# First-layer attention probabilities by products of stacked queries and keys

## The edit

In the first layer, the probabilities are no longer scaled by POOL nor transposed by PE. The scores are still computed as before, and their row maxima and the sums of their exponentials are taken as before, in a single work tile. From the maxima and sums ACT and POOL form the negative logarithm of each row's sum of exponentials (a guess from the bits of the sum, then two correction steps), as a high and a low part; DVE transposes them, and four DMAs place them in two rows of a stacked tile `q_st`, two issued by SyncE and two by ScalarE. The other 96 rows of `q_st` hold a head's high, low and again high queries: POOL issues eight DMAs of 64 KB for each head group, SyncE the ninth. `k_st` holds the keys' high, high and low parts, loaded by SyncE in six DMAs for each batch, and two rows of ones. One matmul of 98 rows by 77 keys and 512 columns for each head then gives the logarithms of the probabilities with the keys by rows, and ACT takes the exponential where it copied before. The lag of this step is 5 slots (4 before) and that of the values 7 (6 before); the second layer keeps its own. Some first loads are issued later, and the `x` loads of a first-layer half move by one slot.

```diff
@@ constants of attention_block
-    PV_LAG = (6, 8)
+    T_LAG = (5, 4)
+    PV_LAG = (7, 8)
+    STACK = 3 * D + 2
+    KS_PARTS = ((0, 3), (3, G))
@@ helpers
+        def load_key_stack(sp, m, part):
+            g0, g1 = KS_PARTS[part]
+            for r, hl in enumerate((0, 0, 1)):
+                src = keys[0].rearrange("g (h d) e b l -> d (g h) e b l", d=D)[:, HG * g0:HG * g1, hl, m]
+                dst = k_st[r * D:(r + 1) * D, g0:g1].rearrange("p g (h l) -> p (g h) l", l=L)
+                sp.dma_start(dst.bitcast(F32), src).then_inc(ks_in[part], 16)
+        def place_lse(queue, blocks, m, par, g, layer):
+            queue.wait_ge(lseT_done, G * m + g + 1)
+            rows = q_st[3 * D:STACK, (par * G + g) % 2].rearrange("p h (t q r) -> p (h t) q r", t=NT, r=BLK)
+            for q in blocks:
+                queue.dma_start(rows[:, :, q, :].bitcast(F32), pipT[q * BLK:q * BLK + 2]).then_inc(lse_in, 16)
+        def negative_lse(pool, m, par, g, layer):
+            ...
+            for step in range(2):
+                pool.wait_ge(log_exp, 3 * q + 2 + step)
+                tt(log_e, log_e, den[:, b], ALU.mult).then_inc(lse_step, 1)
+                pool.wait_ge(lse_step, 6 * q + 2 * step + 1)
+                tt(log_n, log_n, log_e, ALU.subtract).then_inc(lse_step, 1)
+            ...
+            tt(hi, by_head(row_max[:, b]), by_head(log_n), ALU.add).then_inc(lse_step, 1)
+            tt(log_e, row_max[:, b], log_n, ALU.add).then_inc(lse_step, 1)
+            pool.wait_ge(lse_step, 6 * q + 6)
+            tt(lo, by_head(log_e), hi.bitcast(F32), ALU.subtract).then_inc(lse_done, 1)
+        def stack_again(sp, m, par, g, layer):
+            ring = (par * G + g) % 2
+            sp.wait_ge(qs_hi[ring], stack_count(m, par, g))
+            sp.dma_start(q_st[2 * D:3 * D, ring].bitcast(F32), q_st[0:D, ring].bitcast(F32)).then_inc(qs_again[ring], 16)
+        def stack_from_pool(pool, m, par, g, layer):
+            pool.wait_ge(q_lo, G * m + g + 1)
+            if not (isinstance(m, int) and m == 0 and g < 2):
+                pool.wait_ge(t_ready, 10 * m + 2 * g - 2)
+            if not first(m, g):
+                pool.wait_ge(gate_done, G * m + g)
+            nc.gpsimd.tensor_tensor(gate, gate, gate, ALU.mult).then_inc(gate_done, 1)
+            ring = (par * G + g) % 2
+            for r, landed in enumerate((qs_hi, qs_lo)):
+                for h in range(HG):
+                    pool.dma_start(q_st[r * D:(r + 1) * D, ring, h].bitcast(F32),
+                                   q_hl[h * D:(h + 1) * D, r, g].bitcast(F32)).then_inc(landed[ring], 16)
@@ SyncE, each slot
+                    if cur == 0 and has_prev and slot in (1, 5):
+                        part = slot // 5
+                        sp.wait_ge(t_ready, 10 * n - 4 * (1 - part))
+                        load_key_stack(sp, n, part)
+                    if u := lse_unit(n, par, cur, prev, slot, lag=3):
+                        stack_again(sp, *u)
+                        place_lse(sp, range(0, P // BLK, 2), *u)
@@ GpSimd, each slot
-                    if u := s_unit(*a):
+                    if u := lse_unit(*a, lag=3):
+                        negative_lse(pool, *u)
+                    if u := stack_unit(*a):                      # lag 2, every second slot
+                        stack_from_pool(pool, *u)
+                    if (u := s_unit(*a)) and u[3] == 1:
                         normalise(pool, *u)
@@ ScalarE, each slot
+                    if u := lse_unit(*a, lag=3):
+                        m, mp, g, _ = u
+                        log_guess(m, mp, g)
...
+                    if u := lse_unit(*a, lag=3):
+                        log_step(u[0], u[2])
...
-                        nc.scalar.activation(buf[0:WIN, 2 * hp:2 * hp + 2, :], t_ps[0:WIN], ACT.Copy).then_inc(t_copied, 1)
+                        rows, what = ((L, ACT.Exp), (WIN, ACT.Copy))[layer]
+                        nc.scalar.activation(buf[0:rows, 2 * hp:2 * hp + 2, :], t_ps[0:rows], what,
+                                             bias=log_c[0:rows, 1:2] if layer == 0 else 0.0).then_inc(t_copied, 1)
...
+                    if u := lse_unit(*a, lag=3):
+                        place_lse(nc.scalar, range(1, P // BLK, 2), *u)
@@ VectorE, each slot
-                    if su:
-                        softmax_front(*su)
                     pu = pv_unit(*a)
                     if pu and pu[3] == 0:
                         split_o_lo(*pu)
+                    if su:
+                        softmax_max(*su)
+                    if u := lse_unit(*a, lag=3):
+                        transpose_lse(*u)
+                    if su and su[3] == 0:
+                        softmax_sub(*su)
                     if su and su[3] == 0:
                         key_sums(*su)
-                        key_sums_inverse(*su)
@@ TensorE
+            def log_probs(m, mp, i, layer):
+                g, hp = divmod(i, 2)
+                ring = (mp * G + g) % 2
+                if hp == 0:
+                    pe.wait_ge(qs_lo[ring], stack_count(m, mp, g))
+                    pe.wait_ge(qs_again[ring], again_count(m, mp, g))
+                    pe.wait_ge(lse_in, 16 * (P // BLK) * (G * m + g + 1))
+                    ...
+                for hh in range(2):
+                    h = 2 * hp + hh
+                    mm = nc.tensor.matmul(t_ps[0:L, hh, :], k_st[0:STACK, g, h * L:(h + 1) * L], q_st[0:STACK, ring, h, :],
+                                          start=True, stop=True)
+                mm.then_inc(t_ready, 1)
```

More of the change, by code:

```diff
@@ L19 @@
+import math
 from contextlib import ExitStack
@@ L46 @@
 EPS = 1e-12
+LOG_UNIT = math.log(2.0) / 2 ** 23
+LOG_BIAS = math.log(2.0) * (127 - 0.043)
 WIN = 96
@@ L626, in attention_block @@
         pipT = sb("pipT", [P, HT, BLK])
-        e = sb("e", [P, G, E_ROW])
+        e0 = sb("e0", [P, E_ROW])
+        with ExitStack() as early:
+            q_st = early.enter_context(nc.sbuf_tensor("a_q_st", [P, 2, HG, S], F32R))
+            k_st = early.enter_context(nc.sbuf_tensor("a_k_st", [P, G, GL], F32R))
+        e14 = sb("e14", [P, G - 1, E_ROW])
+        prod = sb("prod", [P, HT, L])
+        e = [e0[:]] + [e14[:, g] for g in range(G - 1)]
         pT = [sb(f"pT{i}", [P, HG, S]) for i in range(2)]
@@ L807, in pair_view, with softmax_cols @@
             g, tp = divmod(i, 2)
-            return e_v[g][:, 2 * tp:2 * tp + 2, :, 0:keys_of(layer)]
+            return e_v[g if layer == 1 else 0][:, 2 * tp:2 * tp + 2, :, 0:keys_of(layer)]
+        def softmax_cols(tile, m, par, i, layer):
+            g, tp = divmod(i, 2)
+            if layer == 1:
+                return tile[:, 0, 0:2 * HG]
+            return tile[:, (par * G + g) % 2, tp * 2 * HG:(tp + 1) * 2 * HG]
         def split_x_lo(pool, n, k, par):
@@ L856, in _, with load_rest @@
             wait_context_stores(sp)
-            for g in range(G):
+            for g in range(3):
                 sp.wait_ge(keys_zeroed, g + 1)
                 load_keys(sp, 0, g, 0)
[L860 to L865, removed]
+            load_key_stack(sp, 0, 0)
+            def load_rest(slot):
+                if slot == 3:
+                    sp.wait_ge(zeroed, 2)
+                    load_values(sp, 0, 0)
+                    sp.wait_ge(keys_zeroed, 4)
+                    load_keys(sp, 0, 3, 0)
+                if slot == 4:
+                    sp.wait_ge(keys_zeroed, G)
+                    load_keys(sp, 0, 4, 0)
+                    load_key_stack(sp, 0, 1)
+                if slot == 5:
+                    load_gram(sp, 0, 0)
+                    for layer in range(2):
+                        sp.dma_start(bias_c[:, layer], bias[layer]).then_inc(small_in, 16)
+                    sp.dma_start(mask_c, mask).then_inc(small_in, 16)
             def half(n, par, cur, prev, nxt):
@@ L1007, in exponentials @@
                                      ACT.Copy).then_inc(att_done, 1)
-                act.wait_ge(rden_done, 10 * m + i)
+                if not first(m - B, i):
+                    act.wait_ge(rden_done, 10 * (m - B) + i)
+                if isinstance(m, int) and m == B and tp == 0 and g in (1, 2):
+                    act.wait_ge(t_ready, 10 * B - (2, 0)[g - 1])
                 for b in range(2):
@@ L1059, in key_sums, with transpose_lse @@
                 dve.wait_ge(exp_done, c)
-                nc.vector.tensor_reduce(den[:, 0, :].rearrange("p (t h) -> p t h", h=HG), pair_view((m, mp, i, layer)),
+                nc.vector.tensor_reduce(softmax_cols(den, m, mp, i, layer).rearrange("p (t h) -> p t h", h=HG), pair_view((m, mp, i, layer)),
                                         AX.X, ALU.add).then_inc(den_done, 1)
             def key_sums_inverse(m, mp, i, layer):
[L1064 to L1072, removed]
+                if not first(m - B, i):
+                    dve.wait_ge(prob_done, 10 * (m - B) + i)
+                dve.wait_ge(exp_done, 10 * m + i + 1)
```

(30 more changed lines are left out.)

129 lines of the change are left out of this document (95 added, 34 removed).

## What the kernel has to compute

```python
q = _split_heads(hidden_states @ Wq.T, H)      # H = 20 heads of D = 32
k = _split_heads(text @ Wk.T, H)               # 77 keys of each batch
v = _split_heads(text @ Wv.T, H)
scores = einsum('bhsd,bhld->bhsl', q, k) * sm_scale
probs = softmax(scores, axis=-1)
out = merge_heads(einsum('bhsl,bhld->bhsd', probs, v)) @ Wo.T + bo + residual
...
# the second layer: 73 text keys and 4 image keys, an image softmax whose logits
# also hold a normalised product of probs_t and the context; then W_out and residual
```

## Where the time went without the edit

| | before |
|---|---|
| time, median of 3 runs (lowest to highest) | 1270.63 us (1269.2 to 1271.7) |
| the profiled execution: its time, its span | 1270.19 us, 1268.4 us |
| PE busy | 1234.4 us (97%) |
| PE weight loads busy | 1029.5 us (81%) |
| DVE busy | 744.2 us (59%) |
| ACT busy | 630.8 us (50%) |
| POOL busy | 445.9 us (35%) |
| granted TensorE clock, of full speed | 0.997 |
| DMA packets, bytes | 105354, 123.08 MB |

### Its profile

How to read it: one execution, slowest core, us unless ns; L and a number is a source line. 1 busy time by engine, 2 the same in 40 slices (tenths; PEclk the granted TensorE clock), 3 DMA queues, 4 the chain that set the end, 5 groups by cost and what they waited for, 6 DMA issues and landing times.

```text
span 1268.4 us, 23618 instructions
## 1 busy us (share of the span) xinstructions
PE 1234.4 (97%) x7742; PEld 1029.5 (81%) x7742; DVE 744.2 (59%) x1363; ACT 630.8 (50%) x2013; POOL 445.9 (35%) x391
## 2 busy tenths in 40 slices
PE   8999998999999999999999999999999999999987
PEld 8999976787778777877788888888888888888865
DVE  4324367666666666665556666666666666666654
ACT  4223425444444444444656656555555555656541
POOL 1200015333232423233344453444435444354341
PEclk9999999999999999999999999999999999999999
DMA  6788622232231313135334231312312122131121
GB/s 234 242 301 294 253 58 52 71 92 81 64 97 55 102 49 108 52 106 154 101 85 132 56 92 42 88 29 57 91 42 89 27 67 81 43 89 28 55 78 43
DMA packets 105354, 123.08 MB, mean 97 GB/s; under 512 B 43579, under 2 KB 69163, under 8 KB 104975
## 3 DMA queue, kind: packets, MB, share of 16 engines
q1 hardware_dynamic: 101551, 104.80, 27.5%
q0 software_dynamic: 3680, 16.78, 3.8%
HBM read 82.95 MB, written 37.26 MB: 95 GB/s over the span
## 4 chain that ended last, share of the span: by engine, by line
PE 88%; DVE 4%; ACT 3%; issue 2%; DMA 1%; POOL 1%; SPq 1%; DVEq 0%; ACTq 0%; POOLq 0%
PE a_proj_ps L1279 39%; PE a_t_ps L1221 10%; PE a_s_ps L1198 10%; PE a_o_ps L1256 6%; PE ups L498 6%; PE ups L495 6%; PE a_t_ps L1237 5%; PE a_g_ps L1237 4%; ACT a_e L1012 2%; PE mps L572 1%; PE a_s_ps L1279 1%; DVE a_o_hl L1038 1%; DVE a_prod L1084 1%; DMA x1T<-a_outs 0%; DVE a_e L1054 0%
## 5 line engine op out<-in xcount | busy, mean ns | idle before, releaser
L822 POOL TENSOR_TENSOR a_e<-a_e,a_den 128x616 f32<-128x616 f32 (+1 forms) x160 | 191.3, 1195 | 586.2 <-DVE a_den L1072 586.1
L1279 PE MATMUL a_proj_ps<-x_hl,wq_hl 128*128 128x512 f32 x1200 | 304.8, 398 | 1.4 <-PEq L139 1.4
L1279 PE MATMUL a_proj_ps<-a_o_hl,wo_hl 128*128 128x512 f32 x1155 | 295.6, 400 | 5.6 <-DVE a_o_hl L1038 5.6
L1279 PEld LDWEIGHTS a_proj_ps<-x_hl,wq_hl 128*128 128x128 f32 x1200 | 216.8, 188 | 59.3 <-issue 15.1
L1279 PEld LDWEIGHTS a_proj_ps<-a_o_hl,wo_hl 128*128 128x128 f32 x1155 | 209.2, 189 | 61.9 <-issue 14.3
L985 ACT ACTIVATE a_pT<-a_t_ps 96x1024 f32<-96x1024 f32 x160 | 163.4, 1022 | 156.9 <-PE a_t_ps L1221 90.1
L1012 ACT ACTIVATE a_e<-a_s_ps,a_row_max 128x73 f32<-128x73 f32 x640 | 194.2, 337 | 0.0
L1198 PE MATMUL a_s_ps<-a_key_bd,a_q_hl 128*128 128x308 f32 x960 | 174.6, 317 | 5.7 <-issue 2.6
L1221 PEld LDWEIGHTS a_t_ps<-a_ident,a_e 128*96 128x96 f32 x1280 | 141.7, 126 | 41.0 <-issue 30.2
L1221 PE MATMUL a_t_ps<-a_ident,a_e 128*96 128x128 f32 x1280 | 167.4, 274 | 2.1 <-ACT a_pT L985 2.1
L1198 PEld LDWEIGHTS a_s_ps<-a_key_bd,a_q_hl 128*128 128x128 f32 x960 | 139.1, 189 | 13.7 <-issue 7.7
(11 more groups left out here) (103 smaller groups left out, 1333.2 us busy)
## 6 DMA issues: line engine op xcount, KB each, us to landing
a_res<-xT SPq DMA_DIRECT2D x40, 256.0 KB, 3.0
x1T<-a_outs SPq DMA_DIRECT2D x40, 256.0 KB, 3.1
a_xraw<-x1T SPq DMA_DIRECT2D x40, 256.0 KB, 2.8
a_xraw<-xT SPq DMA_DIRECT2D x35, 256.0 KB, 2.8
a_res<-x1T SPq DMA_DIRECT2D x35, 256.0 KB, 3.6
outT<-a_outs SPq DMA_DIRECT2D x35, 256.0 KB, 3.1
keys<-kst SPq DMA_DIRECT2D x20, 308.0 KB, 3.4
a_key_bd<-keys SPq DMA_DIRECT2D x320, 19.2 KB, 2.2
```

Source lines behind the costliest of these rows:

```text
L822: nc.gpsimd.tensor_tensor(v, v, r.unsqueeze(3).to_broadcast([P, 2, HG, keys_of(layer)]), ALU.mult).then_inc(prob_done, 1)
L1279: mm = nc.tensor.matmul(bank, w[:, a, k, c * P:(c + 1) * P], rhs[:, b, k, :], start=(k == 0 and a == b == 0), stop=(k == k_of - 1 and a == 1))
```

## Expected

The prediction took PE to bound the kernel where the change acts, in the first layer. From 1270.6 us it took 46 us off PE and gave back 24 us of waits: 1249 us, 8 times in 10 between 1222 and 1280 us.

## Timing with the edit

New time over old: 1.0111, so slower.

The changed kernel takes 1285.35 us (median of 4 runs, 1281.8 to 1287.64) against 1270.35 us (median of 4 runs): a ratio of 1.0111 with a 95% interval of 1.0087 to 1.0136. It is slower by 15 us, 1.1%, and outside the range of the forecast.

The account below looks back on a forecast made before the run.

Parts of the forecast that it names:

- That PE bounds the first layer: First layer, where the change acts: PE is busy for 50.00 of 50 us at full clock, so it sets the pace.
- 46 us off PE: PE, 80 first-layer slots: 640 transposes at 0.132 us go (84.5 us), 160 matmuls at 0.243 us come (38.9 us).
- An issue on POOL costs 0.87 us whatever its size: POOL's query DMAs: issues priced like large loads, 0.87 to 0.90 us each, so eight hold POOL for 7.0 us a group.
- About 0.6 us of waiting for each group, 24 us in all: PE's next scores wait for DVE's subtraction, behind POOL's issues and logarithm: 0.6 us for each of 40 groups, 24 us back.
- ACT's and SyncE's issues fit into their idle time: ACT and SyncE: their added DMA issues fit into idle time; the sum gives them no term.

## Review

### Why the prediction was wrong

**The main cause.** The kernel works in halves, each the work of one batch in ten slots. It is 15 us slower because its first half takes 56.3 us instead of 42.1 us (+14.2 us), while the seven steady first-layer halves together gained only 4.8 us of the 30 us that their matmuls saved. In both places the new work between the row sums and the log products (POOL's issues and logarithm, VectorE's transpose, the issues by SyncE and ScalarE) waits in order on four engines. In steady halves this is shown by undoing it in two ways. Without POOL's eight query transfers for a group each half took 53.2 us instead of about 56.8 us. With VectorE's subtraction ahead of its transpose of the log rows and all log rows issued by SyncE, six of seven took 53.2 us too, and the kernel 1262.1 us. In the first half PE has no output projection to hide this chain. The trace shows its waits there: 8.9 us for ScalarE's exponentials of the log products (4.4 us before for the copies in their place), and 3.5 us for the subtraction (none before). The two longest of the former, 2.55 and 2.86 us, come because ScalarE, ahead of its exponential, waits 3.4 and 2.8 us for a step of POOL's logarithm. No run moved the exponential ahead of the step that waits, so this link is read from the trace and not shown by an edit.

**That PE bounds the first layer: right for the steady halves only.** It was busy for 50.00 of 50 us there. But the first half was taken for one like the others, and is not: PE idled for 5.7 of its 42.1 us already before. In the slots without a projection PE had some 1.9 to 2.9 us of work, and the slots of 2.9 to 3.9 us were ended by waits for ScalarE's copy. The step that failed is this one, that the gain of PE and the 0.6 us of waiting hold for all 40 head groups alike: a head group of two of those slots went from about 7 to 12.3 us. The forecast gives this half 46/8 us less matmul time and 5 x 0.6 us of waiting, so 2.7 us of gain; it lost 14.2 us, 16.9 us of the 36 us by which the forecast missed. By this sum the kernel would have been at about 1268.5 us without that miss, inside the stated range.

**46 us off PE: the direction right, the size too large.** I had divided busy sums by counts: 0.132 us for a transpose, 0.243 us for a matmul of 512 columns. Eight transposes take 0.79 to 0.84 us from their start to the start of what follows them in the trace before, not the 1.06 us of the sum, because the modelled ends of matmuls overlap with what follows. The two new matmuls took 0.46 to 0.53 us, as sized. (The six score matmuls behind them also give way sooner, after 0.85 instead of 0.93 us.) Undisturbed, as without POOL's transfers of queries, a half takes 53.2 us against about 57.4: 4.2 us a half, 0.42 us a slot against the 0.57 us forecast, or 34 us for eight halves. So 46 us was 12 us too much.

**An issue on POOL costs 0.87 us whatever its size: wrong.** It took 0.50 us for 64 KB, 3.97 us for eight. The Trainium skill (DMA: Bandwidth & Descriptors, "Anatomy of one DMA — SWDGE (gpsimd) path") has descriptor generation as a small cost that varies; between 0.50 us for these and 0.85 to 0.93 us for most loads of 1.3 to 1.6 MB, this case's traces agree.

**About 0.6 us of waiting for each group, 24 us in all: right in mechanism and size for the steady halves.** Against the same kernel without POOL's query transfers they lost 397.4 - 372.2 = 25.2 us in 35 groups, 0.72 us each, and the chain was the one forecast: issues ahead of the logarithm on POOL, VectorE's subtraction behind it, PE's scores behind that. With the subtraction put first alone the kernel took 1268.6 us. The size is in part luck, as it rested on issues of 0.87 us and they took 0.50 us. The cheaper issues did not shorten the wait, because the wait is not only POOL's work: its low part of x waits for ScalarE's high part (77.0 us of waits between 240 and 620 us), which stands behind ScalarE's wait for the transposed log rows.

**ACT's and SyncE's issues fit into their idle time: wrong.** They were put at nothing. ScalarE takes 1.3 us for its two issues and waits for the rows ahead of them, which closes the loop. With the subtraction first in both kernels, giving ScalarE's issues to SyncE took the time from 1268.6 to 1262.1 us. The Trainium skill (Perfetto Trace Analysis, "DMA Optimizations") has that balancing DMAs among SyncE, ScalarE and GpSimd may help where descriptor generation is the bottleneck. Here it cuts both ways: in steady halves SyncE alone was better, and in the first half, with the subtraction first and without POOL's query transfers, SyncE issued for 44.3 of 56.4 us and PE waited 7.0 us for rows that SyncE alone issued.

**The clock.** From 197.4 to 224.7 us the granted clock was at 0.5 (1.2 GHz), after waits of PE of 1.10, 0.56 and 1.25 us between pieces of 0.7 to 1.1 us. In the changed kernel it costs little: with twelve more matmuls in each slot without a projection the clock stayed at 2.4 GHz and the first half took 54.3 instead of 56.3 us.

**What stays open.** No run brought the first half near its 42.1 us. Without POOL's issues it took 53.1 us, with the subtraction first 53.8 us, with both 50.9 us, and first loads issued ahead of the slots made it 60.8 us. Some 9 us are thus not assigned. The traces show SyncE's queue, and ScalarE's wait for the logarithm ahead of its exponential of the log products, as what comes next, but no run isolates them. The clock is a third candidate: with both edits it was at 0.5 for 20.5 us of that half, and no run kept it up there. The last of the steady halves took 58.1 us with the subtraction first and 59.0 us with SyncE issuing all log rows besides, where the others took 53.2 to 55.4 us; why was not tested. Where the layers meet, 4.6 us were lost; in the trace PE waits 1.4 us there for ScalarE's copy when log products and transposes use one bank in the same slot, and the clock is at 0.5 for 3.4 us (644.6 to 648.0 us); this was not tested either.

### What to carry to other kernels

A pipeline that is bound by one engine in its steady state has stretches where it is not, its first and last passes and the seams between stages: price a longer chain of small steps there by itself, since nothing hides it. Draw the order of waits on each in-order engine before adding a step that waits for a slow neighbour. Putting such a step behind the work that frees the bottleneck's buffers took the changed kernel from 1285.4 to 1268.6 us here, by the order of two instructions alone. Take a saving on PE from start to start in the timeline, not from busy sums of modelled matmuls.

### What the runs showed of the hardware

- A DMA issued by POOL holds it for 0.496 us (median of 320, 64 KB from 32 rows of queries each), against 0.85 to 0.93 us for most loads of 1.3 to 1.6 MB.
- SyncE needs about 0.6 us for each issue of 19 KB of keys and 1.4 us for two transfers of log rows, so that 39.9 us of the 56.3 us first half go into issues.
- Two short stalls of PE for which the profile names no releaser, 1.29 and 1.75 us, came with 6.8 us at half clock, from 847.2 us on, in a kernel that differed only in an unrelated half.
